# Half of a scan's drives made by ScalarE and TensorE instead of VectorE and GpSimd, with a reordered front

**Trace summary.** How to read it: one execution, slowest core, us unless ns; L and a number is a source line. 1 busy time by engine, 2 the same in 40 slices (tenths; PEclk the granted TensorE clock), 3 DMA queues, 4 the chain that set the end, 5 groups by cost and what they waited for, 6 DMA issues and landing times.

```text
span 434.4 us, 6842 instructions
## 1 busy us (share of the span) xinstructions
PE 355.4 (82%) x2092; PEld 199.5 (46%) x2092; DVE 304.8 (70%) x517; ACT 201.4 (46%) x331; POOL 213.1 (49%) x338
## 2 busy tenths in 40 slices
PE   4083387858778898899999489999999999899997
PEld 1021132322333433356657365555556555465477
DVE  1949999999999766334333888688888888417445
ACT  1765333343433063122221224788888888734111
POOL 0101789988888103788764064765555554210000
PEclk9778587998969999999999795899999999989999
DMA  7995233433441002342112400000000000000002
GB/s 221 371 355 149 97 127 114 143 101 106 134 145 49 0 2 97 85 86 61 60 38 90 141 0 0 5 1 2 0 0 0 0 0 2 2 2 1 0 26 72
DMA packets 18682, 31.32 MB, mean 72 GB/s; under 512 B 3869, under 2 KB 11781, under 8 KB 18661
## 3 DMA queue, kind: packets, MB, share of 16 engines
q1 hardware_dynamic: 17221, 27.12, 19.1%
q0 software_dynamic: 1440, 3.93, 3.3%
HBM read 26.85 MB, written 4.19 MB: 71 GB/s over the span
## 4 chain that ended last, share of the span: by engine, by line
PE 58%; DVE 26%; issue 9%; ACT 3%; DMA 2%; POOL 1%; SPq 1%; DVEq 0%
PE ps L692 8%; PE ps L572 6%; PE ps L657 5%; DVE state L1109 4%; PE ps L645 4%; PE ps L678 4%; DVE state L1125 4%; PE ps L668 3%; PE ps L780 3%; PE ps L804 3%; PE ps L590 3%; PE ps L526 3%; DVE ps L1102 2%; DVE state L1120 2%; PE ps L444 2%
## 5 line engine op out<-in xcount | busy, mean ns | idle before, releaser
L1305 DVE TENSOR_REDUCE row_max<-ps 128x4 f32<-128x1024 f32 x64 | 78.0, 1222 | 22.4 <-PE ps L657 22.4
L879 ACT ACTIVATE decay<-delta,neg_a 128x1020 f32<-128x1020 f32 x24 | 27.5, 1146 | 47.6 <-DVE state L1109 29.9
L657 PE MATMUL ps<-turnedT 24*128 24x256 f32 x256 | 41.3, 366 | 1.9 <-DVE row_max L1305 0.7
L1429 POOL TENSOR_TENSOR rot<-state,c_rows 128x1024 f32<-128x1024 f32 x15 | 35.1, 2358 | 8.9 <-DVE state L1120 6.7
L433 PE MATMUL ps<-bc,ident 96*128 96x512 bf16 x32 | 11.4, 441 | 33.9 <-DVE state L1109 23.5
L1429 POOL TENSOR_TENSOR read<-state,c_rows 128x1024 f32<-128x1024 f32 x16 | 37.3, 2353 | 1.5 <-DVE state L1109 1.0
L678 PE MATMUL ps<-queryT,turnedT 26*128 26x256 f32 x256 | 33.2, 336 | 4.4 <-ACT drive L966 1.3
L444 PE MATMUL ps<-rot,consts 128*128 128x512 f32 x64 | 35.9, 714 | 0.7 <-POOL rot L1429 0.7
L1109 DVE TENSOR_TENSOR_SCAN state<-decay,ps 128x1024 f32<-128x1024 f32 x16 | 35.6, 2270 | 0.0
L966 ACT ACTIVATE state<-ps 128x1024 f32<-128x1024 f32 x32 | 32.8, 1024 | 4.9 <-PE ps L678 3.7
L966 ACT ACTIVATE drive<-ps 128x1024 f32<-128x1024 f32 x32 | 32.8, 1025 | 4.5 <-PE ps L678 3.5
(11 more groups left out here) (219 smaller groups left out, 819.5 us busy)
## 6 DMA issues: line engine op xcount, KB each, us to landing
c_rows<-bc_saved_rows SPq DMA_DIRECT2D x16, 512.0 KB, 3.7
gu_w<-in_gu_w SPq DMA_DIRECT2D x9, 512.0 KB, 9.1
drive<-bc_saved_rows SPq DMA_DIRECT2D x8, 512.0 KB, 4.4
down_w<-in_down_w SPq DMA_DIRECT2D x9, 256.0 KB, 9.3
x_tok<-in_x SPq DMA_DIRECT2D x1, 1024.0 KB, 7.8
scaled_rows<-decay SPq DMA_DIRECT2D x4, 256.0 KB, 2.2
read<-routed_rows SPq DMA_DIRECT2D x4, 256.0 KB, 3.7
out<-x_tok SPq DMA_DIRECT2D x8, 128.0 KB, 1.7
```

The costliest lines, as they stand in the source:

```text
L657: ins = mm(ps[:, ROW_BANKS[g], j * L:(j + 1) * L], rowsT[rows_of(g, SPLIT), k, j * P:(j + 1) * P], keysT[rows_of(g, SPLIT), k, :], start=T ...
L879: nc.scalar.activation(into[:, :, 1:], delta[:, et, :].rearrange("p (b l) -> p b l", b=NB)[:, :, 1:], ACT.Exp, scale=neg_a[:, et, bass.ds( ...
L1305: vec.tensor_reduce(row_max[:, k % 2, :, 2 * pair:2 * pair + 2].rearrange("p j g -> p g j"), ps[:, ROW_BANKS[2 * pair]:ROW_BANKS[2 * pair] ...
L1429: pl.tensor_tensor(products[k][:, et, :], state[:, et, :], c_rows[:, k, :], ALU.mult) \
```

**Starting point.**

| what | value |
|---|---|
| median of 3 runs (lowest, highest) | 438.05 us (436.28, 438.26) |
| time of the profiled execution, and its span | 436.26 us, 434.4 us |
| first scan begins; pair 0 ends; pair 7 ends | 43.0; 53.4; 143.0 us |
| one later pair (each of the seven) | 12.80 us |
| gate (both tiles) ends; stage of experts and attention | 148.3 us; from about 150 us to the end |
| busy over the span: PE, DVE, ACT, POOL | 82%, 70%, 46%, 49% |
| mean granted TensorE clock | 0.921 of full speed |

**Reference program.**

```python
x = einsum(in_proj_w, ctx); u = silu(causal_conv4(x) + conv_b)          # 256 channels x 1024 tokens
dt_lo, B, C = split(x_proj_w @ u)                                       # 8, 16 and 16 rows of 1024
delta = softplus(dt_proj_w @ dt_lo + dt_proj_b); A = -exp(A_log)
for t in tokens:                                                        # per batch, channel and state n
    state[n] = state[n] * exp(delta_t * A[n]) + (delta_t * u_t) * B_t[n]
    y_t = sum_n state[n] * C_t[n]
y = (y + D * u) * silu(layernorm(x_in))
x = x_in + y    # then experts, cross attention with 32 heads, and experts again
```

**Change tried.** Of each pair the even state's drives are now made token by token: du is turned once by PE (tokens on partitions), ACT scales each 128-token block by that token's B (a scalar per partition, eight operations of 128x256), and PE turns the blocks back into PSUM (sixteen transposes). The odd state's two drives are made by DVE from B's row that a DMA spreads; POOL makes none, and PE spreads no B. Decay and state have two buffers, for even and odd states; the second decay buffer is the place of experts 0 and 1's weights, whose loads move behind the last scan. In the front the convolution goes ahead of the layer-norm statistics, tile by tile; the split of B and C into three bf16 parts goes; silu(z) moves behind the last decay; and the weight loads that stood at the head of the queue are issued behind the first rows of B and C and ahead of the third row of C. Lines that are removed stand in the kernel above and are left out of the diff, but for POOL's drive.

```diff
...
+        drive_sb, b_rows, b_row0 = drive[:, 0, :], drive[:, 1, :], gate_z[:, 0, :]
+        decays_of = [decay, gu_w[:, 0:2].rearrange("p e c f -> p e (c f)")]
+        states = [state, u]
+        duT = rot[:, NG // 2:].rearrange("p (t g) w c -> p t (g w c)", t=NT)
+        even_rows = gate_z[:].rearrange("p k (t d) -> p (k t) d", d=DM)
+        odd_drives = [drive_sb, xdbl_all[:]]
...
+            def load_b(n, into, done):
+                sp.dma_start(into, bc_saved_rows[n:n + 1, :].to_broadcast([P, TOK])).then_inc(done, 16)
+            def load_c(n):
+                if n >= 2:
+                    for et in range(KT):
+                        sp.wait_ge(read_done[et], n - 1)
+                sp.dma_start(c_rows[:, n % 2, :], bc_saved_rows[DS + n:DS + n + 1, :].to_broadcast([P, TOK])) \
+                  .then_inc(c_loaded[n % 2], 16)
+            sp.wait_ge(xdbl_copied, 2)
+            sp.dma_start(bc_saved_rows, xdbl[0:2 * DS, :]).then_inc(bc_saved, 16)
+            sp.wait_ge(bc_saved, 16)
+            load_b(0, b_row0, b0_loaded)
+            load_c(0)
+            load_b(1, b_rows, b_loaded)
+            load_c(1)
+            sp.dma_start(router_w[:], h["router_w"].rearrange("(k p) e -> p k e", p=P)).then_inc(shared_w_loaded, 16)
+            sp.dma_start(gu_w[:, NE], h["gu_w"][NE].rearrange("(k p) f -> p k f", p=P)).then_inc(shared_w_loaded, 16)
+            sp.dma_start(down_w[:, NE], h["down_w"][NE].rearrange("(k p) f -> p k f", p=P)).then_inc(shared_w_loaded, 16)
+            for e in range(2, NE):
                 sp.dma_start(gu_w[:, e], h["gu_w"][e].rearrange("(k p) f -> p k f", p=P)).then_inc(ffn_w_loaded, 16)
                 sp.dma_start(down_w[:, e], h["down_w"][e].rearrange("(k p) f -> p k f", p=P)).then_inc(ffn_w_loaded, 16)
...
+            for pair in range(1, DS // 2):
+                load_c(2 * pair)
+                sp.wait_ge(drive_done, 2 * pair + 2)
+                load_b(2 * pair + 1, b_rows, b_loaded)
+                load_c(2 * pair + 1)
+            for et in range(KT):
+                sp.wait_ge(scan_done[et], DS)
+            for e in range(2):
+                sp.dma_start(gu_w[:, e], h["gu_w"][e].rearrange("(k p) f -> p k f", p=P)).then_inc(ffn_w_loaded, 16)
+                sp.dma_start(down_w[:, e], h["down_w"][e].rearrange("(k p) f -> p k f", p=P)).then_inc(ffn_w_loaded, 16)
             for b in range(NB):
...
+            for et in range(KT):
+                pe.wait_ge(du_done, et + 1)
+                if et == 1:
+                    pe.wait_ge(cols_ready, 2)
+                for t in range(NT):
+                    ins = nc.tensor.transpose(drive_ps[1][:, t * P:(t + 1) * P], du[:, et, t * P:(t + 1) * P], ident)
+                ins.then_inc(cols_turned, 1)
+            def turn_even(pair, et):
+                pe.wait_ge(even_ready, pair)
+                if isinstance(pair, int) and pair == 1:
+                    pe.wait_ge(scan_done[0], 2)
+                    pe.wait_ge(cols_ready, 3)
+                else:
+                    pe.wait_ge(scan_done[et], 2 * pair - 1)
+                for t in range(NT):
+                    ins = nc.tensor.transpose(drive_ps[et][:, t * P:(t + 1) * P],
+                                              even_rows[:, t, et * P:(et + 1) * P], ident)
+                ins.then_inc(drive_turned[et], 1)
...
+                             skip_group_check=True)
+                ins.then_inc(y_added[et], 1)
+            add_y(0, 0, 0)
+            turn_even(1, 1)
+            turn_even(1, 0)
+            add_y(0, 0, 1)
+            add_y(1, 1, 0)
+            with nc.tensor.Fori(1, DS // 2 - 1) as pair:
+                add_y(2 * pair - 1, 1, 1)
+                add_y(2 * pair, 0, 0)
+                turn_even(pair + 1, 0)
+                add_y(2 * pair, 0, 1)
+                turn_even(pair + 1, 1)
+                add_y(2 * pair + 1, 1, 0)
...
             for c in range(2):
                 act.wait_ge(xdbl_done, c + 1)
                 nc.scalar.copy(xdbl[:, c * HALF:(c + 1) * HALF], xdbl_ps[:, c * HALF:(c + 1) * HALF]) \
                     .then_inc(xdbl_copied, 1)
+            act.wait_ge(ln0_stats, 1)
+            act.wait_ge(cols_set, 1)
+            own.then_wait(nc.scalar.activation(ln_var[:], mean_var[:, :, 1], ACT.Ln, bias=eps_col[:]))
+            nc.scalar.activation(rstd[:], ln_var[:], ACT.Exp, scale=-0.5)
+            def decay_of(n, k, et):
+                if not isinstance(n, int):
+                    act.wait_ge(scan_done[et], n - 1)
+                elif n < 2:
+                    act.wait_ge(delta_done, et + 1)
+                else:
+                    act.wait_ge(scan_done[et], n - 1)
+                nc.scalar.activation(decays_of[k][:, et, :].rearrange("p (b l) -> p b l", b=NB)[:, :, 1:],
+                                     delta[:, et, :].rearrange("p (b l) -> p b l", b=NB)[:, :, 1:],
+                                     ACT.Exp, scale=neg_a[:, et, bass.ds(n, 1)]).then_inc(decay_ready[et], 1)
...
+            def copy_duT(et):
+                act.wait_ge(cols_turned, et + 2)
+                nc.scalar.copy(duT[:, :, et * P:(et + 1) * P], drive_ps[1].rearrange("p (t d) -> p t d", d=P)) \
+                    .then_inc(cols_ready, 1)
+            def even_drives(pair):
+                if isinstance(pair, int) and pair == 1:
+                    act.wait_ge(drive_done, 2)
+                    act.wait_ge(cols_ready, 3)
+                else:
+                    for et in range(KT):
+                        act.wait_ge(drive_turned[et], pair - 1)
+                for t in range(NT):
+                    ins = nc.scalar.activation(even_rows[:, t, :], duT[:, t, :], ACT.Identity,
+                                               scale=b_cols[:, t, bass.ds(2 * pair, 1)])
+                ins.then_inc(even_ready, 1)
+            def ahead_of(pair):
+                decay_of(2 * pair - 1, 1, 1)
+                even_drives(pair)
                 for et in range(KT):
...
+                    decay_of(2 * pair, 0, et)
+                decay_of(2 * pair + 1, 1, 0)
+            act.wait_ge(cols_turned, 1)
+            nc.scalar.copy(b_cols[:].rearrange("p t n -> p (t n)"), b_cols_ps).then_inc(cols_ready, 1)
+            decay_of(0, 0, 1)
+            copy_duT(0)
+            decay_of(1, 1, 0)
+            copy_duT(1)
+            ahead_of(1)
+            with nc.scalar.Fori(2, DS // 2) as pair:
+                ahead_of(pair)
+            decay_of(DS - 1, 1, 1)
+            nc.scalar.preload_act_table_set("silu_and_others")
+            act.wait_ge(relu_done, 1)
+            for et in range(KT):
+                act.wait_ge(drive_turned[et], DS // 2 - 1)
+            for b in range(NB):
+                for et in range(KT):
+                    t = 2 * b + et
+                    ins = nc.scalar.activation(gate_z[:, et, b * L:(b + 1) * L], x_tok[:, t, :], ACT.Silu,
+                                               bias=shift[:, t:t + 1], scale=rstd[:, t:t + 1])
+            ins.then_inc(z_done, 1)
+            nc.scalar.preload_act_table_set("natural_log_exp_and_others")
...
+            for et in range(KT):
+                dve.wait_ge(tap0_done, et + 1)
+                for j in range(TAPS - 1):
...
+                    else:
+                        own.then_wait(ins)
+            dve.wait_ge(x_loaded, 16)
+            layer_norm_stats(ln0_stats, range(NT))
             for et in range(KT):
                 dve.wait_ge(abs_done, et + 1)
+                if et == 0:
+                    vec.scalar_tensor_tensor(out=shift[:], in0=mean_var[:, :, 0], scalar=-1.0, in1=rstd[:],
+                                             op0=ALU.mult, op1=ALU.mult)
                 vec.tensor_scalar(state[:, et, :], dt_ps[et], dt_b[:, et, :], 0.0, ALU.add, ALU.max) \
                    .then_inc(relu_done, 1)
...
+            def step_sizes(et):
                 dve.wait_ge(log_done, et + 1)
                 dve.wait_ge(relu_done, et + 1)
...
+                vec.tensor_tensor(du[:, et, :], delta[:, et, :], u[:, et, :], ALU.mult).then_inc(du_done, 1)
+                dve.wait_ge(du_done, et + 1)
+            def drive_by_row(out, et, b_row):
+                vec.tensor_tensor(out, du[:, et, :], b_row, ALU.mult).then_inc(drive_done, 1)
+            def scan(n, k, et, source):
+                dve.wait_ge(decay_ready[et], n + 1)
+                if not isinstance(n, int) or n >= 2:
+                    dve.wait_ge(read_done[et], n - 1)
+                vec.tensor_tensor_scan(states[k][:, et, :], decays_of[k][:, et, :], source, 0.0,
+                                       ALU.mult, ALU.add).then_inc(scan_done[et], 1)
+            step_sizes(0)
+            dve.wait_ge(b0_loaded, 16)
+            drive_by_row(drive_sb, 0, b_row0)
+            dve.wait_ge(drive_done, 1)
+            dve.wait_ge(cols_set, 1)
+            scan(0, 0, 0, drive_sb)
+            step_sizes(1)
+            drive_by_row(drive_ps[0], 1, b_row0)
```

(177 more changed lines are left out.)

92 lines of the change are left out of this document (26 added, 66 removed).

**Forecast.** VectorE was taken to bound the scan stage. From 438 us, 7.5 came off for seven pairs and 7.5 for pair 0 ending earlier, and 2.5 was added for queue delay: 425.5 us, between 420 and 432.

**Outcome.** Slower: a run takes 4.1% more time than it did.

The kernel became slower: 456.24 us median of four runs (454.24 to 456.48) against 437.28 us, ratio 1.041 (95% interval 1.039 to 1.044).

| trace, us | before | after |
|---|---|---|
| first scan begins | 43.0 | 32.1 |
| pair 1 begins (pair 0 ended) | 53.4 | 53.65 |
| one later pair | 12.80 | 15.3 (the first 13.4) |
| last scan ends | 143.0 | 159.1 |
| gate of the second tile begins | 147.0 | 166.7 |

A forecast was written before the change was run, and what follows sets the result against it.

The forecast's parts named there:

- VectorE's work falls from four scans and three drives to four scans and two drives, 11.5 us, and a pair to about 11.7: Scan stage: VectorE loses one drive a pair, 12.8 us of work becoming 11.5; seven pairs give back about 7.5 us.
- GpSimd's four products need 9.4 us and fit below that: Scan stage: GpSimd keeps four of five products, about 9.4 us a pair, below VectorE's about 11.7 us.
- Two buffers for state and decay leave every wait a scan or more of slack: Scan loop: with state and decay double-buffered, every wait was to have at least one scan of slack.
- Pair 0 ends 7.5 us earlier: Front: convolution ends near 17 us instead of 22.3, silu(z) and the split leave the path; about 7.5 us gained.
- The weight loads ahead of the third row of C cost 2.5 us once: Load queue: some twenty weight loads make C's third row and B's next row late once, for about 2.5 us.
- TensorE at its low clock is the strongest way to a slower kernel: Pairs: sixteen products and sixteen transposes make 15.8 us, 3 over before; kernel about 450 us; chance of slower 0.05.

**Why the prediction was wrong.**

The main cause: the change gave VectorE instructions with both inputs in SBUF, and these take turns with GpSimd's products, which read SBUF all the time. A pair is two states of the scan, an even and an odd one, for two tiles of channels. In each pair two drives of 1.19 us, two scans of about 2.2 us and four products of about 2.2 us (without the time for which they stand) now go one after the other, which makes 15.6 us; the later pairs took 15.3 us, against 12.8 before. Four measurements carry this. With the products cut to 64 of their 1024 columns the kernel took 422.4 us and a pair 11.1 us. With one operand of one scan in four moved from PSUM to SBUF in the old kernel, and nothing of the change, it took 446.1 us against 436.8. With no rows of B and C loaded in the loop the changed kernel still took 455.5 us and a pair 15.3 us, so the loads are not the cause. With the odd drives written to PSUM, and the order of TensorE's turns and of the loads then set for it, the changed kernel took 427.4 us against 437.8, and a pair 11.5 us.

The Trainium skill states this rule in "SBUF — State Buffer", section "Who interferes with whom": a VectorE instruction with two SBUF inputs contends with a GpSimd instruction that reads SBUF, and the one that is second waits until the first has finished. The trace agrees: a scan issued at 91.14 us under products that ended at 93.42 us ended at 95.57. So semaphores are not all that orders the engines here: that scan had begun, and stood.

Point by point:

- *VectorE's work falls from four scans and three drives to four scans and two drives, 11.5 us, and a pair to about 11.7.* Right as far as the work goes: a pair took 11.5 us with the odd drives in PSUM and both orders set for it, 11.1 us with small products.
- *GpSimd's four products need 9.4 us and fit below that.* This is the step that failed. The 2.35 us of a product came from a loop in which no VectorE instruction had two inputs in SBUF. In the new loop products took 3.4 to 3.5 us on average and the odd scans up to 4.4 us. Adding up each engine on its own could not show this; the operands' places, which the diff names (`odd_drives` are two SBUF buffers), could.
- *Two buffers for state and decay leave every wait a scan or more of slack.* Not so either, though it did not set the time as the kernel stood: with the rows of B and C loaded once and none in the loop it still took 455.5 us. Once the odd scans no longer stood, the waits came out one after the other: 446.5 us with TensorE's turns of the even drives queued late, 442.8 us with the row of B asked for late, 427.4 us with both put right.
- *Pair 0 ends 7.5 us earlier.* The convolution ended at 17.5 us as forecast (17), and the first scan began 11 us earlier than before. The gain was lost inside pair 0, where du, a drive and a scan of VectorE stood for GpSimd's first products, some 2 us each; pair 1 began at 53.65 us, 0.3 us later than before. With the products cut it began at 47.8 us, 5.6 us earlier than before, so 1.9 us of the forecast's gain was missing even then; why stays open.
- *The weight loads ahead of the third row of C cost 2.5 us once.* Right in kind: with the products cut VectorE stood 3.4 us for the row behind them. In the changed kernel the delay was hidden, since pair 1 began late.
- *TensorE at its low clock is the strongest way to a slower kernel.* The wrong rival: the granted clock was 0.89 to 1.00 of full speed in the later pairs, and TensorE was busy 10.4 of 15.3 us. That its 15.8 us a pair lie near the 15.3 measured is chance. Its 450 us do not follow from its own terms either: 3 us more in each of seven pairs, with nothing gained in the front, make 459. No rival named the contention.
- The tail added 3.6 us that the sum did not have. GpSimd's last product stood for VectorE's last scan and ended 2.1 us behind it, in place of 0.2; that is 1.9 us. The eight additions to y that TensorE made behind that product then took 5.40 us in place of 3.70: it had waited 4.5 us for the product, and its granted clock was 0.5 of full speed, the lower of its two levels, from 161.6 to 165.1 us, where before it was 1.00. That is the other 1.7 us: here, though not in the pairs, the low clock did cost time.

In all, 15.8 us in the pairs, 3.6 us in the tail and 0.3 us by which pair 1 began later make up the 19.8 us by which the span grew, to within 0.1 us. The 427.4 us of the mended kernel lie in the range that was forecast, but not by the forecast's sum: its pair 0 still ended at 53.6 us, and the whole gain is that of the seven pairs, which took 11.5 us each in place of 12.8.

**What to carry to other kernels.**

Where VectorE and GpSimd work side by side, count as one queue all VectorE instructions with two SBUF inputs and all GpSimd instructions that read SBUF, as here, where the sum of that queue gave 15.6 us a pair and 15.3 were measured. An operand of VectorE in PSUM takes its instruction out of that queue; for two scans a pair this alone brought 456.2 us down to 446.5. An odd place for an operand in a tuned loop, such as a decay kept in PSUM, may be there for that reason. When such a contention is taken away, look for the wait that is next, and expect more than one.

**What the runs showed of the hardware that was not expected.**

- Time for which an instruction is held counts as its busy time in the profile: VectorE and GpSimd both read 15.30 us of 15.30 in a pair of the kernel without loads in the loop, while VectorE had about 11.5 us and GpSimd 9.4 us of work of their own. A busy share of 100% is then no sign that the engine is full. A mean that grows from 2.27 to 4.4 us at equal shape, split by operand names, is the sign.
- Which of the two stands depends on who starts first: in the old kernel with one scan reading only SBUF the scan, begun first, kept 2.29 us and only the products behind it grew, to 3.42 us on average; in the changed kernel both grew.
